# Second-layer attention scores from two fp32r parts on strips of 32 partitions instead of eight bf16 terms on 64

## The chip, the cores and the metric

One core of one Trainium2 chip runs the whole program. The metric is the device time of one execution in microseconds, given as the median of several runs. A profiled execution adds a trace of every engine: TensorE (PE, with its weight loads listed apart as PEld), VectorE (DVE), ScalarE (ACT), GpSimd (POOL) and the queue of SyncE (SP).

## The reference, cut to what matters

Two transformer-like layers run over 2048 tokens of width 128 (four batches of 512). Layer 0 has a linear attention and a mixture of eight experts with one chosen; layer 1 has a causal attention and a mixture of eight experts with two chosen. The change is in the scores of layer 1's attention:

```
q = q / (sqrt(sum(q*q)) + 1e-10);  k = k / (sqrt(sum(k*k)) + 1e-10)
q, k = rope(q), rope(k)                       # heads of 8 numbers
k = repeat(k, 4, axis=2)                      # 16 query heads share 4 key heads
scores = einsum('bhqd,bhkd->bhqk', q, k) / sqrt(8)
scores = where(causal, scores, -1e30);  attn = softmax(scores)
out = einsum('bhqk,bhkd->bhqd', attn, v) @ w_o
```

Queries and keys are fp32, and the sum over 8 numbers has to keep close to fp32 accuracy. A head is only 8 wide, so the kernel lays several products of parts of a number one below the other in the contraction rows of one matmul.

## The kernel before, in words

Each engine has its own program, written out by hand, and waits on semaphores; instructions of one engine run in the order in which they are written. Layer 1's attention works in 16 groups `gi` (four batches `b` times four key heads `g`). Each group has five score tiles `t` (list `TILES`): two tiles of two blocks 512 columns wide, two of four blocks (384, 384, 128, 128), one of four blocks of 256. Blocks alternate between two PSUM banks.

`score_tile` (L1046 to L1063) computes a tile on PE: at L1059 one matmul for each block, from `kT` (weights) and `qT` (moving), then at L1062 one bf16 matmul for each block that adds the causal mask. ACT takes the exponential of the tile at L801, and `pv_step` (L1077) multiplies by the values. `o_transposes` (L1089), `divide` (L1522, L1524, on DVE), `ao_transposes` (L1095), `wo_matmuls` (L1101) and `wo_add` (L1531, on DVE) finish a group or a batch.

How a batch gets its `qT` and `kT`: PE computes q, k and v in two pieces `("qkv", b, i)` (L1029), DVE copies them out (`take_qkv`, L1433 to L1438), and four DVE steps follow: `pack_norm` (L1451 to L1457), `pack_rotate` (L1465 to L1468), `pack_split` (L1472 to L1476: three bf16 parts s1, s2, s3 of each number) and `pack_lay` (L1484, L1491, L1493: 8 terms of 8 numbers for every query head, and the same for every key head, twice, since two heads share 128 rows). Then PE transposes six pieces `("tr", b, j)` (L1039 for q, L1044 for k, eight bf16 transposes each), and ACT copies each out of PSUM (L702 for q, L706 for k).

The order is set by three lists. `FIRST` holds the pieces of batch 0, ahead of the loop over groups. `BEHIND[gi, t]` puts a later piece behind a score tile: ("tr", 2, 5), for example, stands at (7, 3). `PACK[gi, t]` says where DVE takes a pack step: batch 2's at (4, 0), (4, 4), (5, 0) and (5, 1), batch 3's at (6, 2), (6, 4), (7, 0) and (7, 4). Within one (gi, t), DVE takes `divide(gi - 1)` (at t = 3) and `wo_add` ahead of pieces and pack steps. `pack_lay(b)` waits until the last transpose piece of batch b - 1 has read `qpack` and `kpack`.

Ahead of the loop, DVE does `pack_norm` to `pack_lay` for batch 0, then two `shared_add` (L504), `layer_norm1(1, 1, CPB)`, `finish0(3)` and `layer_norm1(2, 2)` (L1341, L1191 to L1200, and L1361 to L1363); while it does so, GpSimd splits the second layer's expert weights in `split_experts` (L612, L614, L619). The routing of layer 1 (pieces "logits" at (1, 4) and "ranks" at (2, 3), `place(1)` at (2, 4)) releases 32 indirect DMAs of GpSimd that scatter token rows into expert order (L623). After group 7 (`BLOCKS_AFTER`) the engines run the expert blocks of layer 1: SP loads the first sorted blocks once all scatters have landed (L346), PE waits for `p_set`, `o_out`, `ao_set` and the block's load, transposes a block (L444), ACT copies it (L390), DVE subtracts (`x_low`, L515), and PE multiplies in fp32r (L457). Then come groups 8 to 15.

Of the kernel before, what the change touches and what calls it, by code (L numbers as in the profile page):

```python
# [6 lines left out]
F32 = mybir.dt.float32  # L7
BF16 = mybir.dt.bfloat16
# [21 lines left out]
NORM_EPS = 1e-10  # L30
TERMS = 8
VW = 32
# [53 lines left out]
def build(nc, x_d, wq_d, wk_d, wvT_d, wfc_d, gamma_d, beta_d, gate_d, shg_d, shu_d, shd_d,  # L86
# [3 lines left out]
    def sb(name, shape, dt=F32):  # L90
        return ctx.enter_context(nc.sbuf_tensor(name, shape, dt))
# [4 lines left out]
    with ctx:  # L96
# [33 lines left out]


        arenaA = sb("arenaA", [P, 12288])
        Ks = arenaA[:, 0:4096].rearrange("p (c k) -> p c k", c=CPB)
# [4 lines left out]
        pT = arenaA[:, 0:4096].rearrange("p (r n) -> p r n", n=1024)  # L138
        qT = arenaA[:, 4096:8192].bitcast(BF16).rearrange("p (t u n) -> p t u n", t=2, n=N)
        kT = arenaA[:, 8192:10240].bitcast(BF16).rearrange("p (t g n) -> p t g n", t=2, n=N)  # L140
        xnT1 = arenaA[:, 10240:12288]
# [12 lines left out]
        tB = arenaB[:, 1280:1920]  # L154
        qpack = arenaB[:, 2048:4096].bitcast(BF16).rearrange("p (h t d) -> p h t d", t=TERMS, d=HD)
        kpack = arenaB[:, 4096:5120].bitcast(BF16).rearrange("p (h r t d) -> p h r t d", r=2, t=TERMS, d=HD)
        s1 = arenaB[:, 5120:5440].bitcast(BF16)
        s2 = arenaB[:, 5440:5760].bitcast(BF16)
        s3 = arenaB[:, 5760:6080].bitcast(BF16)
        ao = arenaB[:, 6144:6656].rearrange("p (c n) -> p c n", n=D)  # L160
# [52 lines left out]
        def bank(i):  # L213
            return ps[:, i, :]
# [462 lines left out]
        def _(sc):  # L677
# [9 lines left out]
            def take_piece(piece):  # L687

                if piece[0] not in ("x", "tr"):
                    return  # L690
                sc.wait_ge(piece_ps, piece_no(*piece))
                b = piece[1]
                if piece[0] == "x":
                    nc.scalar.activation(xnT1[:, b * N:(b + 1) * N], bank(piece_bank(piece_no(*piece))),
                                         ACT.Copy).then_inc(piece_out, 1)
                    return
                j = piece[2]
                if j == 0 and b >= 2:
                    sc.wait_ge(s_ps, (b - 1) * G1 * NT)
                src = bank(piece_bank(piece_no(*piece))).bitcast(BF16)  # L700
                if j < CPB:
                    nc.scalar.activation(qT[:, b % 2, :, j * P:(j + 1) * P],  # L702
                                         src.rearrange("p (u n) -> p u n", n=P), ACT.Copy).then_inc(piece_out, 1)
                else:
                    k = 2 * (j - CPB)
                    nc.scalar.activation(kT[:, b % 2, :, k * P:(k + 2) * P].rearrange("p g (k n) -> p k g n", k=2),  # L706
                                         src.rearrange("p (k g n) -> p k g n", k=2, g=G1), ACT.Copy).then_inc(piece_out, 1)

# [110 lines left out]
        def _(pe):  # L819
# [186 lines left out]
            def fill_piece(piece):  # L1006
# [14 lines left out]
                elif piece[0] == "ranks":  # L1021
                    pe.wait_ge(onehot[1], 1)
                    last = count_ranks()
                elif piece[0] == "qkv":
                    _, b, i = piece
                    pe.wait_ge(piece_out, piece_no("x", b))
                    for k in range(2):
                        c = b * CPB + 2 * i + k
                        last = nc.tensor.matmul(dst[:, k * 192:(k + 1) * 192], xnT1[:, c * P:(c + 1) * P], wqkv[:],  # L1029
                                                start=True, stop=True)  # L1030
                else:
                    _, b, j = piece
                    if j in (0, CPB):
                        pe.wait_ge(packed, 2 * b + 1 + (j == CPB))
                    dst = dst.bitcast(BF16)
                    if j < CPB:
                        for u in range(H1 // 2):
                            two = qpack[:, j * H1 + 2 * u:j * H1 + 2 * u + 2].rearrange("p h t d -> p (h t d)")
                            last = nc.tensor.transpose(dst[:, u * P:(u + 1) * P], two, identb[:])  # L1039
                    else:  # L1040
                        for k in range(2):
                            for g in range(G1):
                                two = kpack[:, (2 * (j - CPB) + k) * G1 + g].rearrange("p r t d -> p (r t d)")
                                last = nc.tensor.transpose(dst[:, (k * G1 + g) * P:(k * G1 + g + 1) * P], two, identb[:])  # L1044
                last.then_inc(piece_ps, 1)

            def score_tile(n):
# [7 lines left out]
                for hh, kc, bk, col in TILES[t]:  # L1055
                    h = g * HPG + hh
                    rows = slice(64 * (h % 2), 64 * (h % 2) + 64)
                    w = N - kc * P
                    nc.tensor.matmul(banks[:, bk, col:col + w], kT[rows, b % 2, g, kc * P:(kc + 1) * P],  # L1059
                                     qT[rows, b % 2, h // 2, kc * P:N], start=(col == 0), stop=False)  # L1060
                for hh, kc, bk, col in TILES[t]:
# [100 lines left out]
        def _(v):  # L1162
# [306 lines left out]

            def pack_split(b):  # L1470

                link(V.tensor_copy(s1, tA))  # L1472
                link(V.tensor_tensor(tB, tA, s1, ALU.subtract))
                link(V.tensor_copy(s2, tB))
                link(V.tensor_tensor(tA, tB, s2, ALU.subtract))
                link(V.tensor_copy(s3, tA))  # L1476

            def pack_lay(b):

                if b >= 1:  # L1480
                    v.wait_ge(piece_ps, piece_no("tr", b - 1, 5))
                for part, t0, t1 in ((s1, 0, 3), (s2, 3, 6), (s3, 6, 8)):
                    src = part[:, 0:nq * HD].rearrange("p (h o d) -> p h o d", o=1, d=HD).broadcast_to([P, nq, t1 - t0, HD])
                    last = V.tensor_copy(qpack[:, :, t0:t1, :], src)  # L1484
                    if part is not s3:
                        tick(last)
                last.then_inc(packed, 1)
                for j, part in enumerate((s1, s2, s3)):
                    src = part[:, nq * HD:].rearrange("p (h o d) -> p h o d", o=1, d=HD)
                    m = len(range(j, TERMS, 3))  # L1490
                    tick(V.tensor_copy(kpack[:, :, 0, j:TERMS:3, :], src.broadcast_to([P, CPB * G1, m, HD])))  # L1491
                sync()
                V.tensor_copy(kpack[:, :, 1].rearrange("p h t d -> p h (t d)"),  # L1493
                              kpack[:, :, 0].rearrange("p h t d -> p h (t d)")).then_inc(packed, 1)

# [15 lines left out]

            pack_steps = (pack_norm, pack_rotate, pack_split, pack_lay)

# [76 lines left out]


# [25 lines left out]
```

## Time and profile before

| what | value |
|---|---|
| three runs | 505.43, 506.56, 506.51 us; median 506.51 |
| profiled execution, own time | 505.28 us |
| its span, first to last instruction | 503.5 us, so 1.78 us lie around it |
| PE busy | 416.5 us (83%), mean granted clock 0.939 |
| DVE, ACT, POOL busy | 322.4 us (64%), 238.2 us (47%), 141.2 us (28%) |

Times in a trace are microseconds from the first instruction. "Busy" of PE includes the latency of a matmul, so the cost of a PE group is read as the distance between the starts of two groups that follow without a wait. A bracket at the end of a row tells how long the engine sat idle just before, and who released it. The granted clock is given as a share of 2.4 GHz: 1.00 is 2.4 GHz and 0.50 is 1.2 GHz.

### The profile page before, as it was taken

What the parts mean: (1) busy time and instruction counts of PE and PEld (TensorE: products, weight loads), DVE (VectorE), ACT (ScalarE), POOL (GpSimd) and SP (SyncE); (2) the same over time, 40 slices, a digit from 0 to 9 for tenths busy, and PEclk for the clock granted to TensorE, in tenths of its full rate; (3) what the DMA queues carried; (4) which work ended last, traced back from release to release, by engine and by line L of the source; (5) the groups of instructions that cost most, each with busy time, mean ns of one, the idle gap of its engine ahead of it and who ended that gap; (6) DMA issues with size and microseconds to landing.
All of it is one profiled execution on the core that took longest, in us unless ns stands there. A gap on an engine that the chain in (4) does not pass through costs nothing.

```text
span 503.5 us, 9694 instructions
## 1 busy us (share of the span) xinstructions
PE 416.5 (83%) x3289; PEld 293.7 (58%) x3289; DVE 322.4 (64%) x946; ACT 238.2 (47%) x385; POOL 141.2 (28%) x135
## 2 busy tenths in 40 slices
PE   0897999999997998986603689886969999899995
PEld 0777769669674765866502345443548887555443
DVE  5941484789722665789799988685788777400072
ACT  2361340430524553251003655864766666589883
POOL 1200000005713000688285000277700000077700
PEclk9997999999998999999955778998999999999999
DMA  8990000000100221001700000011112323122212
GB/s 258 363 370 1 1 0 1 2 0 28 54 27 21 75 78 48 22 21 30 265 0 1 0 2 1 12 53 53 50 47 75 86 82 87 40 54 55 53 38 59
DMA packets 37672, 31.65 MB, mean 63 GB/s; under 512 B 4224, under 2 KB 35328, under 8 KB 37376
## 3 DMA queue, kind: packets, MB, share of 16 engines
q1 hardware_dynamic: 31616, 22.20, 13.9%
q0 software_dynamic: 3072, 6.30, 4.4%
q10 hardware_dynamic: 2944, 2.59, 1.7%
q8 instruction: 28, 0.46, 0.4%
q14 instruction: 12, 0.10, 0.1%
HBM read 18.75 MB, written 12.32 MB: 62 GB/s over the span
## 4 chain that ended last, share of the span: by engine, by line
PE 60%; DVE 28%; ACT 5%; issue 3%; DMA 2%; ACTq 0%; DVEq 0%
PE ps L824 7%; PE ps L1077 6%; PE ps L474 6%; PE ps L457 6%; PE ps L451 4%; PE ps L1059 4%; PE ps L957 3%; PE ps L1062 3%; PE ps L1000 3%; PE ps L466 3%; DMA arenaA<-in_wfc 2%; DVE arenaB L1484 2%; DVE arenaA L1407 2%; PE ps L968 2%; PE ps L444 2%
## 5 line engine op out<-in xcount | busy, mean ns | idle before, releaser
L801 ACT ACTIVATE arenaA<-ps 128x1024 f32<-128x1024 f32 x80 | 80.1, 1034 | 35.4 <-PE ps L1062 35.1
L629 POOL DMA_INDIRECT xs<-sorted_y,slot x32 | 31.2, 975 | 126.5 <-DMA sorted_y<-yb 117.8
L715 ACT ACTIVATE arenaA<-ps 128x1024 f32<-128x1024 f32 x32 | 32.8, 1025 | 70.0 <-PE ps L824 70.0
L1077 PE MATMUL ps<-arenaA,arenaC 128*32 128x256 f32 (+2 forms) x640 | 50.1, 410 | 0.0
L623 POOL DMA_INDIRECT sorted_x<-xn,slot x32 | 32.0, 1000 | 61.7 <-DVE slot L1297 52.2
L522 DVE TENSOR_TENSOR act<-sg,ps 128x256 f32<-128x256 f32 x62 | 26.1, 421 | 34.0 <-ACT sg L394 33.1
L474 PEld LDWEIGHTS ps<-experts,aT 128*128 128x128 f32 x248 | 34.7, 190 | 20.1 <-issue 18.9
L623 POOL DMA_INDIRECT sorted_x<-xs,slot x16 | 15.7, 984 | 105.4 <-DVE xs L1413 100.8
L474 PE MATMUL ps<-experts,aT 128*128 x248 | 39.1, 280 | 2.5 <-ACT aT L398 2.5
L824 PE MATMUL ps<-high,low 128*128 128x512 f32 x144 | 39.2, 411 | 0.0
L1059 PE MATMUL ps<-arenaA 64*128 64x512 bf16 (+3 forms) x256 | 33.7, 323 | 5.3 <-ACT arenaA L706 2.5
L394 ACT ACTIVATE sg<-ps 128x256 f32<-128x256 f32 x62 | 23.8, 384 | 23.7 <-PE ps L451 11.8
L702 ACT ACTIVATE arenaA<-ps 128x1024 bf16<-128x1024 bf16 x16 | 16.2, 1026 | 37.5 <-PE ps L1039 37.2
L398 ACT ACTIVATE aT<-ps 128x256 f32<-128x256 f32 x62 | 23.8, 384 | 21.3 <-PE ps L466 21.3
L957 PE MATMUL ps<-xn,arenaA 128*128 128x129 f32 x256 | 32.2, 291 | 1.7 <-DVE lg L1333 1.0
L1039 PE MATMUL ps<-identb,arenaB 128*128 128x128 bf16 x128 | 11.7, 249 | 25.6 <-DVE arenaB L1484 24.7
L957 PEld LDWEIGHTS ps<-xn,arenaA 128*128 128x128 f32 x256 | 31.7, 206 | 1.9 <-issue 1.9
L1062 PE MATMUL ps<-maskb,identb 128*128 128x128 bf16 x256 | 29.9, 233 | 0.0
L824 PEld LDWEIGHTS ps<-high,low 128*128 128x128 f32 x144 | 26.6, 189 | 5.6 <-issue 0.2
L1000 PEld LDWEIGHTS ps<-arenaB,arenaA 128*128 128x128 f32 x256 | 29.1, 192 | 0.3
L1000 PE MATMUL ps<-arenaB,arenaA 128*128 128x128 f32 x256 | 29.2, 275 | 0.0
L524 DVE TENSOR_TENSOR act<-act,ps 128x256 f32<-128x256 f32 x62 | 26.1, 421 | 2.1
(198 smaller groups left out, 848.4 us busy)
## 6 DMA issues: line engine op xcount, KB each, us to landing
experts<-in_experts SPq DMA_DIRECT2D x2, 3072.0 KB, 14.5
xb<-sorted_x SPq DMA_DIRECT2D x62, 64.0 KB, 1.8
sorted_y<-yb SPq DMA_DIRECT2D x62, 64.0 KB, 1.6
sorted_x<-zero SPq DMA_DIRECT2D x1, 2496.0 KB, 23.8
sorted_x<-zero SPq DMA_DIRECT2D x1, 1472.0 KB, 16.7
x<-in_x SPq DMA_DIRECT2D x4, 256.0 KB, 6.2
out_x<-x SPq DMA_DIRECT2D x4, 256.0 KB, 2.3
const<-in_const ACTq DMA_DIRECT2D x1, 640.0 KB, 10.6
```

The costliest lines, as they stand in the source:

```text
L457: out = nc.tensor.matmul(bank(2 + t % 2), x_part[:, t % 2, :].bitcast(F32R), w[:].bitcast(F32R)[:, bass.ds(at[t], GU)], start=first, stop= ...
L474: last = nc.tensor.matmul(bank(6 + t % 2)[:, 0:D], aT[:, t % 2, a * P:(a + 1) * P], experts[:, bass.ds(at[t] + (down0 + a * D), D)], start ...
L623: pool.indirect_dma_start(out=xs_dr[l][:, :], out_offset=bass.IndirectOffsetOnAxis(slot[l + k][:, c:c + 1], 0), in_=src(c), in_offset=None ...
L629: pool.indirect_dma_start(out=dst(c), out_offset=None, in_=y_dr[l][:, :], in_offset=bass.IndirectOffsetOnAxis(slot[l + k][:, c:c + 1], 0)) ...
L715: nc.scalar.activation(dst, pair_banks(n), fn).then_inc(unit_out, 1)
L801: nc.scalar.activation(pT[:, n % 4, :].rearrange("p (a n) -> p a n", a=2), pair_banks(n), ACT.Exp, scale=float(1.0 / np.sqrt(np.float32(HD ...
L824: out = nc.tensor.matmul(dst, lhs.bitcast(F32R), rhs.bitcast(F32R), start=first, stop=last)
L957: last = nc.tensor.matmul(dst, Ks[:, i, u * P:(u + 1) * P], xn[:, b * CPB + i, :], start=(i == 0), stop=(i == CPB - 1))
L1000: last = nc.tensor.matmul(bank(4)[:, i * D:(i + 1) * D], QT[:, b % 2, u, i * P:(i + 1) * P], kvw[:, u, :], start=(u == 0), stop=(u == PAIR ...
L1059: nc.tensor.matmul(banks[:, bk, col:col + w], kT[rows, b % 2, g, kc * P:(kc + 1) * P], qT[rows, b % 2, h // 2, kc * P:N], start=(col == 0) ...
L1062: last = nc.tensor.matmul(banks[:, bk, col:col + P], identb[:], maskb[:], start=False, stop=(hh, kc, bk, col) in TILES[t][-2:])
L1077: last = nc.tensor.matmul(bank(4 + gi % 2)[VW * hh:VW * hh + VW, q0:q1], v9[:, b * CPB + kc, g, :], pT[:, (gi * NT + t) % 4, c0:c0 + q1 - q0],
```

## The change

The numbers of a query or key head are split into two parts that fit the fp32r matmul format, high and low, instead of three bf16 parts. Three products (high by high, high by low, low by high) take 24 rows; each head gets a strip of 32 rows, so four heads share the 128 rows. `qT` and `kT` are fp32r and occupy the same SBUF addresses as before. DVE writes the parts straight into `qpack` and `kpack`; `pack_split` and `pack_lay` become `pack_q` and `pack_k`, at the same places of `PACK`, and the wait for the last transpose piece of batch b - 1 moves from the fourth step to the third. A transpose piece is four fp32 transposes instead of eight bf16 ones, and ACT copies 512 fp32 columns instead of 1024 bf16 ones. The columns of w_qkv are permuted ahead of the launch, so that the heads lie on their strips.

```diff
-TERMS = 8
+TERMS = 3
+STRIP = 32
...
-        qT = arenaA[:, 4096:8192].bitcast(BF16).rearrange("p (t u n) -> p t u n", t=2, n=N)
-        kT = arenaA[:, 8192:10240].bitcast(BF16).rearrange("p (t g n) -> p t g n", t=2, n=N)
+        qT = scores_in[:, 0:4096].bitcast(F32R).rearrange("p (t u n) -> p t u n", t=2, n=N)
+        kT = scores_in[:, 4096:6144].bitcast(F32R).rearrange("p (t u n) -> p t u n", t=2, n=N)
...
-                src = bank(piece_bank(piece_no(*piece))).bitcast(BF16)
+                src = bank(piece_bank(piece_no(*piece)))
...
                     if j < CPB:
-                        for u in range(H1 // 2):
-                            two = qpack[:, j * H1 + 2 * u:j * H1 + 2 * u + 2].rearrange("p h t d -> p (h t d)")
-                            last = nc.tensor.transpose(dst[:, u * P:(u + 1) * P], two, identb[:])
+                        for u in range(4):
+                            four = qpack[:, j * H1 + 4 * u:j * H1 + 4 * u + 4].rearrange("p h t d -> p (h t d)")
+                            last = nc.tensor.transpose(dst[:, u * P:(u + 1) * P], four, ident)
                     else:
...
+                        for u in range(4):
+                            c, pair = 2 * (j - CPB) + u // 2, u % 2
+                            four = kpack[:, c * G1 + 2 * pair:c * G1 + 2 * pair + 2].rearrange("p g r t d -> p (g r t d)")
+                            last = nc.tensor.transpose(dst[:, u * P:(u + 1) * P], four, ident)
...
                 for hh, kc, bk, col in TILES[t]:
-                    h = g * HPG + hh
-                    rows = slice(64 * (h % 2), 64 * (h % 2) + 64)
+                    strip = STRIP * (2 * (g % 2) + hh % 2)
+                    rows = slice(strip, strip + TERMS * HD)
                     w = N - kc * P
-                    nc.tensor.matmul(banks[:, bk, col:col + w], kT[rows, b % 2, g, kc * P:(kc + 1) * P],
-                                     qT[rows, b % 2, h // 2, kc * P:N], start=(col == 0), stop=False)
+                    nc.tensor.matmul(banks[:, bk, col:col + w], kT[rows, b % 2, g // 2, kc * P:(kc + 1) * P],
+                                     qT[rows, b % 2, 2 * (g // 2) + hh // 2, kc * P:N], start=(col == 0), stop=False)
...
-            def pack_split(b):
...
-            def pack_lay(b):
+            def pack_q(b):
 
                 if b >= 1:
                     v.wait_ge(piece_ps, piece_no("tr", b - 1, 5))
...
+                src = tA[:, 0:nq * HD].rearrange("p (h o d) -> p h o d", o=1, d=HD)
+                link(V.tensor_copy(qpack[:, :, 0:2, :].bitcast(F32R), src.broadcast_to([P, nq, 2, HD])))
+                V.tensor_tensor(qpack[:, :, 2, :].bitcast(F32R), heads(tA[:, 0:nq * HD]), qpack[:, :, 0, :],
+                                ALU.subtract).then_inc(packed, 1)
+
+            def pack_k(b):
+
+                src = tA[:, nq * HD:].rearrange("p (h o d) -> p h o d", o=1, d=HD)
+                link(V.tensor_copy(kpack[:, :, 0, 0:3:2, :].bitcast(F32R), src.broadcast_to([P, CPB * G1, 2, HD])))
+                link(V.tensor_tensor(kpack[:, :, 0, 1, :].bitcast(F32R), heads(tA[:, nq * HD:]), kpack[:, :, 0, 0, :],
+                                     ALU.subtract))
+                V.tensor_copy(kpack[:, :, 1, 0:TERMS].rearrange("p h t d -> p h (t d)").bitcast(F32R),
+                              kpack[:, :, 0, 0:TERMS].rearrange("p h t d -> p h (t d)")).then_inc(packed, 1)
...
-            pack_steps = (pack_norm, pack_rotate, pack_split, pack_lay)
+            pack_steps = (pack_norm, pack_rotate, pack_q, pack_k)
...
+def heads_on_strips(w):
+
+    q = w[:, 0:H1 * HD].reshape(D, 2, 2, 2, 2, HD).transpose(0, 1, 3, 2, 4, 5).reshape(D, H1 * HD)
+    return np.concatenate([q, w[:, H1 * HD:]], 1)
```

## Rows read from the trace of the kernel before

**Rows 1.** Page, part 4: the chain that ended last, share of the span by engine.

```profile
PE 60%; DVE 28%; ACT 5%; issue 3%; DMA 2%; ACTq 0%; DVEq 0%
```

**Rows 2.** Window of groups 8 to 15: busy us by engine (x instructions), PE clock, DMA share, GB/s.

```profile
437.00:500.00 63.00, 59.26 (x696) 30.36 (x696) 15.70 (x56) 50.52 (x58) 30.60 (x32) 0.97 0.18 49
```

**Rows 3.** Timeline, first pack: start, us, engine, line, operation [idle before, releaser].

```profile
254.03 2.80 POOL L614 TENSOR_TENSOR low<-experts,high 128x1024 fp32r<-128x1024 f32 x1
254.66 2.51 DVE L1472 CAST arenaB<-arenaB 128x640 bf16<-128x640 f32 x1
...
265.45 5.91 DVE L1484 COPY arenaB<-arenaB 128x1536 bf16<-128x1536 bf16 x3
...
268.99 2.10 POOL L619 COPY experts<-experts 128x2048 f32<-128x2048 f32 x1
...
276.07 0.17 DVE L1184 SCALAR_TENSOR_TENSOR nt<-ny,nv 128x8 f32<-128x8 f32 x1
...
291.11 1.65 PE L1029 MATMUL ps<-wqkv,arenaA 128*128 128x192 f32 x4 [3.59 <-DVE arenaC L1438]
```

**Rows 4.** Timeline, the pack of batch 2 and what waits behind it.

```profile
340.26 0.49 DVE L1472 CAST arenaB<-arenaB 128x640 bf16<-128x640 f32 x1
...
340.79 0.83 DVE L1473 TENSOR_TENSOR arenaB<-arenaB 128x640 f32<-128x640 f32 x1
...
345.93 0.68 DVE L1531 TENSOR_TENSOR x<-x,ps 128x512 f32<-128x512 f32 x1
...
346.76 0.63 PE L1089 MATMUL ps<-const,arenaC 128*128 128x128 f32 x4 [4.03 <-DVE x L1531]
```

**Rows 5.** Groups by form, a DVE cast of 1024 columns: busy us, mean ns.

```profile
L1327 DVE CAST selb<-arenaC 128x1024 bf16<-128x1024 f32 x1 | 0.7, 687 | 0.0
```

**Rows 6.** Timeline of PE in group 15: a tile of four blocks, then its mask.

```profile
490.57 0.39 PE L1059 MATMUL ps<-arenaA 64*128 64x384 bf16 x4
490.89 0.40 PE L1062 MATMUL ps<-maskb,identb 128*128 128x128 bf16 x4
```

**Rows 7.** Chain of layer 0: six fp32r matmuls of 512 columns.

```profile
67.31 1.39 PE ps L824 x6
```

**Rows 8.** Timeline of PE: narrow fp32r matmuls; fp32 matmuls behind another tile shape.

```profile
42.59 0.25 PE L882 MATMUL ps<-gate_parts,high 128*128 128x8 f32 x1
...
43.26 0.25 PE L882 MATMUL ps<-gate_parts,high 128*128 128x8 f32 x1
...
479.10 1.16 PE L1101 MATMUL ps<-wo,arenaB 128*128 128x128 f32 x8
480.19 0.64 PE L1077 MATMUL ps<-arenaA,arenaC 128*32 128x256 f32 x8
```

**Rows 9.** Chain of group 2: four fp32 transposes; eight bf16 transposes.

```profile
313.81 0.44 PE ps L1089 x4
...
315.69 0.56 PE ps L1039 x8
```

**Rows 10.** Groups by form: ACT's copies out of PSUM.

```profile
L702 ACT ACTIVATE arenaA<-ps 128x1024 bf16<-128x1024 bf16 x16 | 16.2, 1026 | 37.5 <-PE ps L1039 37.2
...
L726 ACT ACTIVATE high<-ps 128x512 fp32r<-128x512 f32 x4 | 2.4, 590 | 0.0
```

**Rows 11.** Timeline: first of 32 scatters, first load, first expert block.

```profile
323.29 1.04 POOL L623 DMA_INDIRECT sorted_x<-xn,slot  x1 [52.20 <-DVE slot L1297]
...
366.83 7.49 SPq L346 DMA_DIRECT2D xb<-sorted_x  x7
367.04 0.62 PE L1044 MATMUL ps<-identb,arenaB 128*128 128x128 bf16 x8 [0.65 <-ACT arenaA L706]
...
370.99 0.41 PE L444 MATMUL ps<-const,xb 128*128 128x128 f32 x2 [1.90 <-DVE arenaB L1524]
...
372.47 0.48 DVE L515 TENSOR_TENSOR xbT_low<-ps,xbT 128x128 fp32r<-128x128 f32 x2
```

**Rows 12.** DMA issues of that stretch: KB each, median us from issue to landing.

```profile
xb<-sorted_x SPq DMA_DIRECT2D x6, 64.0 KB, 1.9
```

More of the change, by code:

```diff
@@ L129, in build @@
         wo = sb("wo", [P, D])
+        with nc.sbuf_tensor("arenaA_head", [P, 4096], F32), nc.sbuf_tensor("scores_in", [P, 6144], F32) as scores_in:
+            pass
         arenaA = sb("arenaA", [P, 12288])
@@ L154, in build @@
         tB = arenaB[:, 1280:1920]
[L155 to L159, printed above, removed]
+        qpack = arenaB[:, 2048:4096].rearrange("p (h t d) -> p h t d", t=STRIP // HD, d=HD)
+        kpack = arenaB[:, 4096:5120].rearrange("p (h r t d) -> p h r t d", r=2, t=STRIP // HD, d=HD)
         ao = arenaB[:, 6144:6656].rearrange("p (c n) -> p c n", n=D)
@@ L706, in take_piece @@
                     nc.scalar.activation(kT[:, b % 2, :, k * P:(k + 2) * P].rearrange("p g (k n) -> p k g n", k=2),
-                                         src.rearrange("p (k g n) -> p k g n", k=2, g=G1), ACT.Copy).then_inc(piece_out, 1)
+                                         src.rearrange("p (k g n) -> p k g n", k=2, g=2), ACT.Copy).then_inc(piece_out, 1)
             unit_n = [0]
@@ L1034, in fill_piece @@
                         pe.wait_ge(packed, 2 * b + 1 + (j == CPB))
-                    dst = dst.bitcast(BF16)
                     if j < CPB:
-                        for u in range(H1 // 2):
-                            two = qpack[:, j * H1 + 2 * u:j * H1 + 2 * u + 2].rearrange("p h t d -> p (h t d)")
-                            last = nc.tensor.transpose(dst[:, u * P:(u + 1) * P], two, identb[:])
-                    else:
[L1041 to L1044, printed above, removed]
+                        for u in range(4):
+                            four = qpack[:, j * H1 + 4 * u:j * H1 + 4 * u + 4].rearrange("p h t d -> p (h t d)")
+                            last = nc.tensor.transpose(dst[:, u * P:(u + 1) * P], four, ident)
+                    else:
+                        for u in range(4):
+                            c, pair = 2 * (j - CPB) + u // 2, u % 2
+                            four = kpack[:, c * G1 + 2 * pair:c * G1 + 2 * pair + 2].rearrange("p g r t d -> p (g r t d)")
+                            last = nc.tensor.transpose(dst[:, u * P:(u + 1) * P], four, ident)
                 last.then_inc(piece_ps, 1)
@@ L1468, in pack_rotate @@
                 link(V.tensor_tensor(tA, tA, tB, ALU.add))
-            def pack_split(b):
[L1472 to L1476, printed above, removed]
-            def pack_lay(b):
+            def pack_q(b):
                 if b >= 1:
                     v.wait_ge(piece_ps, piece_no("tr", b - 1, 5))
[L1482 to L1494, printed above, removed]
@@ L1601 @@
         t(L0_attn_gamma), t(L0_attn_beta), t(L0_ffn_gate_w), t(L0_ffn_sh_gate), t(L0_ffn_sh_up), t(L0_ffn_sh_down),
-        t(np.concatenate(expert_columns(a(L0_ffn_rt_gate), a(L0_ffn_rt_up), a(L0_ffn_rt_down)), 2).reshape(P, -1)), t(L1_attn_w_qkv), t(L1_attn_w_o),
+        t(np.concatenate(expert_columns(a(L0_ffn_rt_gate), a(L0_ffn_rt_up), a(L0_ffn_rt_down)), 2).reshape(P, -1)), t(heads_on_strips(a(L1_attn_w_qkv))), t(L1_attn_w_o),
         t(a(L1_ffn_Wg).T),
```

## The prediction, on record before the run

> **What bounds the kernel now.** I read the chain that ended last first: PE carries 60% of the span and DVE 28% [rows 1], so the kernel changes its bound from stage to stage, and the stage decides what an edit is worth. I then read the windows and timelines of the second layer. Four stretches matter.
>
> The first pack (244 to 291 us) is DVE's. GpSimd splits the expert weights at the same time, and the two engines take turns: the cast at L1472 starts 0.6 us after a GpSimd operation of 2.80 us and lasts 2.51, until just after that one ends; the three copies of L1484 last 5.91 together [rows 3]. In batch 2, without GpSimd's arithmetic, the same cast takes 0.49 [rows 4]. PE then stands 3.59 us until DVE has taken the next q, k, v piece at 291.1 [rows 3].
>
> Groups 0 to 7 (291 to 371 us) mix PE, ACT and DVE. The clearest DVE stall is in batch 2's pack: `wo_add` (L1531) is queued behind it, and PE waits 4.03 us for it [rows 4]. Beside these groups GpSimd issues 32 scatters, from 323.29; SP's first load can be issued only at 366.83, and PE starts the first expert block at 370.99 [rows 11].
>
> The expert blocks (371 to 437 us) are not touched. Groups 8 to 15 (437 to 500 us) are PE's: 59.26 of 63 us busy at a granted clock of 0.97, against 50.52 of ACT and 15.70 of DVE [rows 2].
>
> **A score tile.** Only the distance of starts tells its cost. The tile of four blocks starts at 490.57 and its mask at 490.89: 0.32 us [rows 6]. Per bank it streams 512 columns, 0.213 us at 2.4 GHz, so the two strips run side by side (one behind the other they would need 0.43), and 0.107 is the change of tile shape with the first weight load. In the new format six matmuls of 512 columns follow each other in 1.39 us, 0.232 each [rows 7], 0.018 more than 0.213. The weight load costs more: fp32r matmuls of 8 or 16 columns have nothing to stream, yet six starts lie 0.67 us apart, 0.112 each [rows 8]. That shows when a load is exposed: eight fp32 matmuls with full loads, behind another tile shape, take 1.09 us [rows 8]; eight times 0.112 is 0.90, so 0.19 is left, where the bf16 tile had 0.107. Fp32r strips are not in this trace. Bounds of the tile: 0.107 + 0.232 = 0.34 if strips overlap as now and loads are no dearer; 0.107 + 2 x 0.232 = 0.57 if the two strips line up. I take the exposed load of the fp32 row, 0.20 + 0.232 = 0.43, as it is the only row with this load behind a change of shape. So a tile costs d = 0.11 more (0.02 to 0.25), and there are 80 tiles, all alike since each streams 512 columns a strip.
>
> **Transposes and copies.** A piece goes from 0.56 to 0.44 us on PE [rows 9], 0.12 less. ACT's copy goes from 1.03 to 0.59 [rows 10], 0.44 less in 24 pieces; it counts only where PE or ACT's next exponential waits for it, as at 367.04, where PE waited 0.65 for such a copy [rows 11].
>
> **DVE's pack.** The five split and seven lay operations take 5.7 us in batch 2 (340.26 to 345.93) [rows 4]. The new ones: a copy of 1024 columns, 0.69 by the cast of that size [rows 5], or 1.3 by twice the 512-column operation of 0.68 [rows 4]; a subtraction of 512, 0.68; three operations of 128 to 384 columns, 0.9 in all by the 0.49 of 640 columns as their top; 0.04 between each two (0.53 from L1472 to L1473, less 0.49). Sum 2.5 (to 3.1): 3.2 us less (2.6 at worst). I take the cast, as it too has one SBUF input and fp32.
>
> **The first pack, in turns with GpSimd.** There, 12 operations of DVE become five. If each waits out one GpSimd operation, they use the five turns of L1472 to L1476 and end about where L1484 starts in the rows, at 265.4, instead of at 272.3. But GpSimd goes on until 271.09 [rows 3], and the two `shared_add` and the layer norm behind the pack now meet it: one two-input addition waits until GpSimd's last copy is about to start (268.99) and takes 0.7, so that copy ends at about 271.7; the statistics (one input) pass beside it, and the operation that started at 276.07 [rows 3] starts behind it, at 271.7. Gain a = 4.4 us. If small operations wait too, 3.8; if the new copies pass without waiting, 5.1. All that follows up to 291.1 is DVE work in a row, so PE's L1029 moves by the same.
>
> **Up to the routing.** Between 291 and the rank counts at 314, PE does ten tiles: + 10 d = 1.1; three transposes give back 0.36, and ACT's shorter copies, where PE waits for one, some 0.5; 0.9 in all. The routing, and with it the first scatter, comes a + 0.9 - 10 d = 4.2 us earlier.
>
> **Where the other gains go.** Behind 314, pack 2 is 3.2 us shorter, which takes most of the 4.03 us stall. `pack_q(3)` meets a new wait: at (7, 0) it stands ahead of `divide(6)` and waits until PE has transposed ("tr", 2, 5), which stands at (7, 3) and in the rows runs from 367.04 to 367.6 [rows 11]; its predecessor `pack_split(3)` waited for nothing there. DVE gets to it about 1.1 us too early, which eats a third of this pack's 3.2 us; `divide(6)`, which PE awaits ahead of the blocks, still ends 0.7 earlier. The attention path would reach the expert blocks some 8 us earlier: 4.2 + 3.2 + 0.7, with ACT's copies against the tiles. It can't start them: SP loads only when all scatters have landed, and from the first scatter (323.29) to the load (366.83) it takes 43.5 us, of which nothing changes [rows 11]; the load lands 1.9 later [rows 12], at 368.7, and PE started at 370.99. So the blocks start 4.2 + 2.3 = 6.5 us earlier, and PE waits for the scatters where it waited for DVE. In the first block DVE's subtraction stood behind the lay, 1.5 us behind PE's transpose (370.99 to 372.47) [rows 11]; up to 0.7 of that goes, of which I count 0.2, as PE comes out of a wait. 6.7 in all.
>
> **Groups 8 to 15.** PE bound, 40 tiles: + 40 d = 4.4. Six pieces give 0.7 on PE, ACT's shorter copies about 0.5: + 3.2 us.
>
> **Sum.** - 6.7 + 3.2 = - 3.5 us; in general - 9.0 + 50 d. Against the profiled execution's own 505.28 (span 503.5) that is 501.8; its own time lies 1.2 below the median of 506.51, within the runs' 505.43 to 506.56, so I say 502. A measurement of this kernel tells about 0.3%, 1.5 us, from no change; 0.3% faster needs d below 0.15, 0.3% slower d above 0.21.
>
> **Rivals.**
>
> Loads hidden, d = 0.02: the loads of two strips start side by side and the bf16 row has only 0.107 around them. - 9.0 + 1.0 = - 8.0, 497.3 us. Against it stands the 0.19 of rows 8. Chance 0.20. The Trainium skill ("TensorE: Matmul & The Clock Gate", Part 3: Packing small matmuls) says that matmuls on distinct row strips start about 4 ns apart and a pack costs one matmul's duration. By that rule the sum would be that of this rival; the overlap of the 64-row strips, 0.32 us, agrees, and no row shows it for fp32r.
>
> Strips in line, d = 0.25: the tile at L1059 takes 0.57, and groups 8 to 15 pay + 8.8 while the blocks start only 5.3 earlier. + 3.5, 508.8 us, slower; it decides from d = 0.18. For it speaks the load of 0.112 for each matmul, four a tile; against it, that bf16 strips overlap and fp32r streams at one column a clock on the full array. Chance 0.22. The same page of the Trainium skill (sections "LDWEIGHTS" and "Weight-path perf modes") puts a weight load of 128 columns at 107 ns and keeps the fast load, in theory a quarter of that for one-byte and half for two-byte weights, to formats other than fp32. An estimate by it: 53 ns more for each of the 16 loads of a group, if none is hidden, is 0.17 a tile and a sum near zero.
>
> The gain of the first pack is lost: if statistics and small operations take turns with GpSimd as well, DVE is at the layer norm only when GpSimd ends, at 271.1 instead of 272.2, and a = 1. The sum is - 0.1, 505.2, no change. For it: no row has statistics beside GpSimd's arithmetic; against it: only casts, copies and two-input operations are seen to take turns. Chance 0.12.
>
> The change doesn't do what it says, as the format runs like plain fp32: rows 8 have 1.09 us for four such products of 128 columns (two instructions each), so a tile would cost about 1.0, d = 0.7, near 530 us. Layer 0 runs fp32r at 0.232 for 512 columns [rows 7]; chance 0.01. The forecast keeps 0.45.
>
> **Range and chances.** The range takes in loads hidden with a small rest (496) and strips in line (509). Faster by over 0.3%: hidden loads, 0.20, and 0.43 of the forecast's 0.45: 0.63. Within 0.3%: the lost gain, 0.12, the forecast's upper edge, 0.02, and strips that overlap in part, 0.01: 0.15. Slower: 0.21 of strips in line and 0.01 of the plain format: 0.22. The forecast's own range is 499 to 504.
>
> **What the changed profile would show.** Starts of L1059 and of the mask 0.43 us apart (0.34 or 0.57 for the rivals). The first transposes of q at about 259 instead of 271.5, the first score tile at about 267.5, PE's L1029 at 286.7. In batch 2, the stall before L1089 under 1 us. First scatter at 319, and PE's first block transpose released by the load, not by DVE. `pack_q(3)` waiting for L1044. Groups 8 to 15 longer by 3 us than before.
>
> **What would make it wrong.** A granted clock of 1.2 GHz in groups 8 to 15, where PE is the bound, would cost tens of us; before, it stood at 0.97 there [rows 2], and strips of 24 rows are new. GpSimd's scatters drawn out by the fp32 copies would move the blocks back, and the two-part split may cost DVE more than a cast if its strided copies run at half the rate.

## The result, and the profile after the change

The changed kernel takes 508.12 us in the median of 20 runs (503.97 to 515.98); the kernel before, run beside it, 504.14 (20 runs, 502.22 to 507.41). The ratio is 1.0051, 95% interval 1.003 to 1.0071: slower by 2.6 us, where 3.5 us faster was forecast. Medians hold every execution; ratios, the microseconds taken from them and the mean granted clocks below leave out executions more than 1.5% slower than the fastest of their kernel, here six of the changed kernel's 20 and none of the other's. The profiled execution took 507.06, its span is 504.9 (before: 505.28 and 503.5).

The terms that were sized on DVE and on the warm tile came out as worked out. First the tile, in the timeline of TensorE (start, us, engine, line, operation), which answers to [rows 6]:

```profile
463.14 0.50 PE L1058 MATMUL ps<-scores_in 24*128 24x384 f32 x4
463.57 0.40 PE L1061 MATMUL ps<-maskb,identb 128*128 128x128 bf16 x4
```

The mask starts 0.43 us behind the tile, where it was 0.32. The two strips overlap, and d is 0.11.

The packs, in DVE's timeline: batch 0's, in turns with GpSimd, and batch 2's without it [rows 3, 4].

```profile
251.74 0.82 DVE L1467 TENSOR_TENSOR arenaB<-arenaB 128x640 f32<-128x640 f32 x1
252.59 1.41 DVE L1474 CAST arenaB<-arenaB 128x1024 fp32r<-128x1024 f32 x1
254.04 2.71 DVE L1475 TENSOR_TENSOR arenaB<-arenaB 128x512 fp32r<-128x512 f32 x1
256.67 1.12 DVE L1481 CAST arenaB<-arenaB 128x256 fp32r<-128x256 f32 x1
257.83 2.40 DVE L1482 TENSOR_TENSOR arenaB<-arenaB 128x128 fp32r<-128x128 f32 x1
260.27 1.08 DVE L1484 CAST arenaB<-arenaB 128x384 fp32r<-128x384 f32 x1
...
265.47 2.00 DVE L1208 TENSOR_SCALAR nv<-mv 128x8 f32<-128x8 f32 x1
...
267.71 1.74 DVE L1181 TENSOR_SCALAR ny<-nt 128x8 int32<-128x8 int32 x1
...
337.46 0.69 DVE L1474 CAST arenaB<-arenaB 128x1024 fp32r<-128x1024 f32 x1
338.19 0.69 DVE L1475 TENSOR_TENSOR arenaB<-arenaB 128x512 fp32r<-128x512 f32 x1
338.80 0.28 DVE L1481 CAST arenaB<-arenaB 128x256 fp32r<-128x256 f32 x1
339.12 0.29 DVE L1482 TENSOR_TENSOR arenaB<-arenaB 128x128 fp32r<-128x128 f32 x1
339.44 0.44 DVE L1484 CAST arenaB<-arenaB 128x384 fp32r<-128x384 f32 x1
```

Alone the five operations take 2.4 us (337.46 to 339.88). Beside GpSimd they end at 261.4, and small operations (L1208, L1181) wait for GpSimd too. Part of the lead is older than the change: in the kernel before the last rotation (L1468) started at 252.94, here at 251.74, 1.2 us earlier, and the first operation that differs at 254.66 [rows 3] and 252.59, 2.1 us earlier, as the rotation took 1.69 us there and 0.82 here.

Now where it was lost, in TensorE's timeline from the second q, k, v piece of batch 1 (L1029) to the rank counts (L830):

```profile
284.53 1.65 PE L1029 MATMUL ps<-wqkv,arenaA 128*128 128x192 f32 x4 [5.48 <-DVE arenaC L1437]
...
296.18 4.96 PE L1019 MATMUL ps<-wg,arenaA 128*128 128x8 f32 x32
301.07 0.66 PE L1076 MATMUL ps<-arenaA,arenaC 128*32 128x128 f32 x8
301.65 0.79 PE L1058 MATMUL ps<-scores_in 24*128 24x512 f32 x2
302.38 0.39 PE L1061 MATMUL ps<-maskb,identb 128*128 128x128 bf16 x2
...
310.89 0.61 PE L1061 MATMUL ps<-maskb,identb 128*128 128x128 bf16 x4
311.29 0.99 PE L1088 MATMUL ps<-const,arenaC 128*128 128x128 f32 x4
312.12 0.22 PE L830 MATMUL ps<-ohb,trib 128*128 128x128 bf16 x1
```

The piece comes 6.6 us earlier than in [rows 3], the rank counts only 2.0 (312.12, before 314.09). Behind the logits (L1019) TensorE works without a gap for 11 us, and everything takes the time it takes at 1.2 GHz: the mask starts 0.73 behind its tile, a mask of four takes 0.61 instead of 0.40. The windows say the same (columns as in [rows 2]): first the kernel before, then the changed one.

```profile
302.00:314.00 12.00, 11.64 (x120) 7.14 (x121) 10.33 (x29) 6.59 (x9) 0.00 (x0) 0.86 0.01 1
314.00:336.00 22.00, 19.72 (x229) 9.53 (x227) 14.37 (x60) 17.04 (x20) 9.96 (x10) 1.00 0.09 29
336.00:348.00 12.00, 6.09 (x60) 3.38 (x60) 10.78 (x23) 4.22 (x6) 9.01 (x9) 0.97 0.16 50
433.00:446.00 13.00, 10.52 (x90) 5.72 (x88) 2.80 (x9) 8.50 (x11) 4.81 (x5) 0.87 0.17 46
```

```profile
302.00:314.00 12.00, 12.00 (x80) 6.36 (x79) 4.67 (x20) 5.78 (x7) 0.00 (x0) 0.58 0.01 1
314.00:336.00 22.00, 19.73 (x204) 10.86 (x202) 15.47 (x58) 15.13 (x20) 11.38 (x11) 1.00 0.10 31
336.00:348.00 12.00, 12.00 (x96) 6.82 (x92) 5.63 (x15) 6.39 (x8) 9.21 (x10) 0.72 0.17 53
433.00:446.00 13.00, 11.94 (x88) 6.51 (x88) 0.84 (x3) 7.85 (x10) 7.10 (x8) 0.74 0.16 45
```

Three stretches lost granted clock: 0.86 to 0.58 behind the logits, 0.97 to 0.72 in group 5, 0.87 to 0.74 at the start of group 8. In the middle one TensorE no longer waits 4 us for DVE; it is busy throughout [rows 4], but at a clock of 0.72.

The first scatter and the first expert block (timelines), which answer to [rows 11]:

```profile
321.30 1.04 POOL L623 DMA_INDIRECT sorted_x<-xn,slot  x1 [51.88 <-DVE slot L1296]
...
362.33 0.71 DVE L1474 CAST arenaB<-arenaB 128x1024 fp32r<-128x1024 f32 x1 [0.63 <-PE ps L1043]
...
367.10 0.99 PE L444 MATMUL ps<-const,xb 128*128 128x128 f32 x2 [3.44 <-DMA xb<-sorted_x]
```

The blocks now wait for the load, 45.8 us behind the first scatter, and `pack_q(3)` waits for TensorE's transposes (L1043).

By stage, in the profiled executions (before, after; the forecast's own steps in brackets): to the q, k, v piece at L1029 291.11 and 284.53, - 6.6 (- 4.4); from there to the first scatter 32.18 and 36.77, + 4.6 (+ 0.2); to the first block 47.70 and 45.80, - 1.9 (- 2.3); to group 8's first tile 66.67 and 67.58, + 0.9 (- 0.2); to the end 65.84 and 70.22, + 4.4 (+ 3.2). The sum is + 1.4 where - 3.5 stood.

### The profile page after: what moved, and what is told of

Same layout as the page of the kernel before. It is cut to its first block, busy times and chain, and to the rows that moved or that the text cites. A ratio compares the mean times of both kernels' runs of the same rounds, so it can differ in the third digit from the quotient of the medians.

```text
span 504.9 us, 9470 instructions
## 1 busy us (share of the span) xinstructions
PE 431.5 (85%) x3189; PEld 310.4 (61%) x3193; DVE 308.2 (61%) x918; ACT 230.1 (46%) x385; POOL 142.4 (28%) x135
## 4 chain that ended last, share of the span: by engine, by line
PE 62%; DVE 21%; POOL 6%; issue 5%; DMA 3%; ACT 2%; ACTq 0%; DVEq 0%; POOLq 0%
PE ps L824 8%; POOL sorted_x L623 6%; PE ps L457 6%; PE ps L474 6%; PE ps L1076 6%; PE ps L1058 5%; PE ps L451 4%; PE ps L957 3%; PE ps L1061 3%; PE ps L1000 3%; PE ps L466 3%; DMA arenaA<-in_wfc 3%; PE ps L444 2%; DVE arenaA L1406 2%; PE ps L968 2%
## 5 line engine op out<-in xcount | busy, mean ns | idle before, releaser
L1076 PE MATMUL ps<-arenaA,arenaC 128*32 128x256 f32 (+2 forms) x640 | 51.4, 419 | 0.0
L623 POOL DMA_INDIRECT sorted_x<-xn,slot x32 | 33.1, 1035 | 61.3 <-DVE slot L1296 51.9
L1058 PE MATMUL ps<-scores_in 24*128 24x512 f32 (+3 forms) x256 | 43.7, 401 | 3.0 <-ACT scores_in L706 1.5
L1058 PEld LDWEIGHTS ps<-scores_in 24*128 24x128 f32 x256 | 22.3, 202 | 24.6 <-issue 16.9
L957 PE MATMUL ps<-xn,arenaA 128*128 128x129 f32 x256 | 31.1, 284 | 1.7 <-DVE lg L1332 1.0
L1513 DVE RECIPROCAL rsum<-ps 128x16 f32<-128x16 f32 x16 | 4.1, 257 | 45.3 <-PE ps L1088 45.2
L957 PEld LDWEIGHTS ps<-xn,arenaA 128*128 128x128 f32 x256 | 30.5, 200 | 1.9 <-issue 1.9
```

The lines of the kernel that those rows point to most:

```text
L623: pool.indirect_dma_start(out=xs_dr[l][:, :], out_offset=bass.IndirectOffsetOnAxis(slot[l + k][:, c:c + 1], 0), in_=src(c), in_offset=None ...
L957: last = nc.tensor.matmul(dst, Ks[:, i, u * P:(u + 1) * P], xn[:, b * CPB + i, :], start=(i == 0), stop=(i == CPB - 1))
L1076: last = nc.tensor.matmul(bank(4 + gi % 2)[VW * hh:VW * hh + VW, q0:q1], v9[:, b * CPB + kc, g, :], pT[:, (gi * NT + t) % 4, c0:c0 + q1 - q0],
```

## The experiments

The theory to be tested: DVE's gain and the warm tile are as sized, and the rest went to stretches in which TensorE is granted 1.2 GHz. Rivals: DVE's gain was worth less; the tile costs more in place than 0.11; or it is the format rather than the row count, or the narrow logits, that keeps the clock down.

**DVE's part put back** (e1_split_kept):

```diff
 def pack_q(b):
+    link(V.tensor_copy(s1, tA))
+    link(V.tensor_tensor(tB, tA, s1, ALU.subtract))
+    link(V.tensor_copy(s2, tB))
+    link(V.tensor_tensor(tB, tB, s2, ALU.subtract))
+    link(V.tensor_copy(s3, tB))
```

> The changed kernel with the five bf16 split operations put back on DVE in front of each pack; nothing reads what they write. Pack of batch 2 from 2.3 us back to about 5.2, score tile unchanged at 0.43. If DVE's shorter pack is worth what the forecast gave it (4.4 us at the first pack, 3.2 at the second, of which the blocks' start takes what the scatters allow): PE's second-batch q, k, v piece (284.5 us in the changed kernel) comes about 4 us later, the first scatter (321.3) 3 to 4 later, the time is 3.5 to 4.5 us above the changed kernel, 1.010 to 1.017 of the kernel before. If the shorter pack is worth little, because other work hid it or the scatters cap it: within 1.5 us of the changed kernel.

Measured: 516.05, ratio 1.0227 (1.0192 to 1.0262), 11.4 us above the kernel before, 8.8 above the changed one: DVE's time is worth twice what was expected here. The first scatter is 5.2 later (326.52), but the first block 12.1 (379.17): SP issued the load at 369.29 already, TensorE was at the last values until 375.5, and then waited 3.69 for no DMA. Here the attention path, with batch 3's longer pack in it, came last and not the scatters.

**DVE's part alone** (e2_bf16_short_pack):

```diff
-pack_steps = (pack_norm, pack_rotate, pack_split, pack_lay)
+pack_steps = (pack_norm, pack_rotate, pack_q, pack_k)   # qpack, kpack stay bf16
```

> The kernel before (bf16 matmuls on 64 rows, bf16 transposes) with the changed kernel's five pack operations, written as three of the eight bf16 terms; the other five terms are zeros that ACT writes once, in a stretch in which it idles, so the scores have less precision. Score tile 0.32 us. This is DVE's part of the change without TensorE's. If the gain of DVE was as sized and TensorE gave it back: q, k, v piece of the second batch near 285.5, stretch at 1.2 GHz behind the logits no longer than the 3.5 us of the kernel before, first scatter 4 to 5 us earlier (318 to 319), time 0.983 to 0.988 of the kernel before. If DVE's gain is lost on the way whatever the tile (in the routing chain, or in the scatters): first scatter within 2 us of 323.3 and time 0.994 to 1.0.

Measured: 496.48, ratio 0.9836 (0.9805 to 0.9866), - 8.3 us, as the first theory had it. The stretch at 1.2 GHz behind the logits was 6.5 us here (301.5 to 308.0), not the 3.5 expected, with 64 rows. The forecast's - 9.0 at d = 0 holds 2.1 us for transposes and copies (0.9 up to the routing, 1.2 in groups 8 to 15) that this kernel does not have, so its figure for DVE alone is - 6.9. DVE's part is not what failed: 8.3 and 6.9 differ by no more than the interval (1.5). The rest of the change cost 10.9 us, not 3.4 (5.5 less 2.1).

**Bf16 on the new strips** (e3_bf16_strips):

```diff
-qT = scores_in[:, 0:4096].bitcast(F32R)...
+qT = scores_in[:, 0:2048].bitcast(BF16)...   # kT alike
```

> The changed kernel with ACT's copies of the transposes written in bf16, so that the score matmuls are bf16 on the same strips of 32 with the same 24 rows; the second parts lose precision. This parts the format from the row count. If the fp32 format makes both the dearer tile and the longer stretch at 1.2 GHz (its weight load is exposed): tile back at 0.32 us, stretch at 1.2 GHz behind the logits 3 to 5 us instead of 11, first scatter 3 us or more earlier than the changed kernel's, time 0.983 to 0.988 of the kernel before. If 24 rows on four strips hold the clock down: tile 0.32, but 8 us or more at 1.2 GHz behind the logits, and time 0.992 to 0.997.

Measured: 499.99, ratio 0.9918 (0.9887 to 0.995), - 4.1 us, with a tile of 0.32 (460.41 to 460.73). It falls between the two readings: the fp32 format costs 6.7, but 4.2 of the 10.9 stay with a bf16 tile. The stretch at 1.2 GHz behind the logits was 8.5 us (299.7 to 308.2), and the mean granted clock 0.921 (eight runs), where the 64-row kernel had 0.938 (six).

**The rows alone** (e6_rows24of64):

```diff
-rows = slice(64 * (h % 2), 64 * (h % 2) + 64)
+rows = slice(64 * (h % 2), 64 * (h % 2) + 3 * HD)
```

> The bf16 kernel with the short pack, its score matmuls reading 24 of the 64 rows of a strip (the other rows hold zeros, so the result stays). Format, weight load, transposes and DVE are those of that kernel: only the row count differs. The bf16 strips of 24 rows were 3.5 us slower than it at a mean granted clock of 0.921 instead of 0.938, and differ in the rows, in the strips of 32 and in the fp32 transposes. If the row count holds the clock down: mean granted clock 0.915 to 0.927, time 499 to 500, 0.989 to 0.992 of the kernel before. If it is the transposes or the layout: clock 0.935 to 0.94 and 496 to 497, 0.982 to 0.986.

Measured: 500.51, ratio 0.992 (0.9891 to 0.995), - 4.0 us; the rows alone cost 4.3 us (within some 2 us, by the two intervals), and what e3 has besides (strips of 32, fp32 transposes, shorter copies) nothing that shows within the same 2 us. The mean granted clock is 0.925 (0.916 to 0.933; with 64 rows 0.923 to 0.948, so single executions overlap). Of the 4.1 us between the two profiled executions 3.2 lie in groups 8 to 15. At the start of group 8, windows of the 64-row kernel, then of the 24-row one:

```profile
432.00:442.00 10.00, 9.32 (x109) 4.61 (x110) 0.55 (x2) 7.96 (x9) 5.98 (x7) 1.00 0.16 41
```

```profile
432.00:442.00 10.00, 9.06 (x65) 4.25 (x63) 0.56 (x3) 6.68 (x7) 5.43 (x6) 0.57 0.18 47
```

Both come out of the same wait (0.69 us for DVE, L530) into the same instructions. With 64 rows the tiles keep 2.4 GHz:

```profile
432.10 0.39 PE L1062 MATMUL ps<-arenaA 64*128 64x512 bf16 x2 [0.69 <-DVE yb L530]
432.43 0.28 PE L1065 MATMUL ps<-maskb,identb 128*128 128x128 bf16 x2
432.64 0.39 PE L1062 MATMUL ps<-arenaA 64*128 64x512 bf16 x2
```

With 24 rows the clock falls and stays at 1.2 GHz until 443:

```profile
432.96 0.39 PE L1062 MATMUL ps<-arenaA 24*128 24x512 bf16 x2 [0.69 <-DVE yb L530]
433.28 0.38 PE L1065 MATMUL ps<-maskb,identb 128*128 128x128 bf16 x2
433.60 0.61 PE L1062 MATMUL ps<-arenaA 24*128 24x512 bf16 x2
434.14 0.39 PE L1065 MATMUL ps<-maskb,identb 128*128 128x128 bf16 x2
...
441.59 0.61 PE L1062 MATMUL ps<-arenaA 24*128 24x512 bf16 x2
...
444.67 0.39 PE L1062 MATMUL ps<-arenaA 24*128 24x512 bf16 x2
444.99 0.28 PE L1065 MATMUL ps<-maskb,identb 128*128 128x128 bf16 x2
```

At 2.4 GHz the tile is the same, 0.32 from tile to mask. Groups 8 to 15 take 68.2 us instead of 65.0. The rows that are left out held zeros, so it is the instruction's row count, not the data.

One pair of executions is no rule, though. The 64-row one was the slowest of e2, with a mean clock of 0.923 against 0.928 in the 24-row one, and from 290 to 370 us it had 0.88 against 0.91. So a mean over the whole execution does not order this pair. The other profiles without filled waits say how far the start of group 8 carries: in its first 12 us the two 64-row kernels had 1.00 (e2) and 0.86 (the kernel before), the seven executions with 24 rows 0.57 to 0.86; and with bf16 tiles groups 8 to 15 took 65.0 and 65.8 us with 64 rows, 66.6 (e3) and 68.2 with 24.

**Fp32 late only** (e7_fp32_late):

```diff
+qs, ks = (qT, kT) if b >= 2 else (qTb, kTb)    # bf16 views for batches 0 and 1
```

> The changed kernel with bf16 score inputs (less precise) for batches 0 and 1, groups 0 to 7, and the fp32 ones of the change for batches 2 and 3, groups 8 to 15. With bf16 throughout it took 500.0, with fp32 throughout 508.1: 8.1 us for 80 tiles at 0.11. By the forecast the 40 late tiles cost 4.4 and of the 40 early ones only ten count, 1.1: 504.4 here, 1.000 of the kernel before, and 2.6 of the 8.1 are then the lower clock of the early groups. If all 80 tiles are on the path and the clock plays no part: 504.0 as well, but with a granted clock in groups 0 to 7 no higher than the changed kernel's. If the late groups lose more to the clock than to the tile: 506 or more, 1.004.

Measured: 504.34, ratio 1.0007 (0.9979 to 1.0034), + 0.4 us: the late 40 tiles cost 4.5 against e3, the forecast's 4.4. The early 40 then cost 2.2 up to the changed kernel's + 2.6, where 1.1 was forecast; with the width of the intervals that is no difference. Of its two readings for 504 the run can't choose by time, and the profiles don't either: from 290 to 370 us the granted clock was 0.90 here and 0.85 in the changed kernel, but 0.85 also in e3, which has the same tiles there.

**Logits in two pieces** (e4_logits_halves):

```diff
-(1, 4): ("logits",),
+(1, 0): ("logits", 0), (1, 4): ("logits", 1),
```

> The changed kernel with the 32 logits matmuls of 8 columns in two pieces: batches 0 and 1 at group 1, tile 0, batches 2 and 3 where all stood, group 1, tile 4. All work is done. If the clock falls because of the run of narrow matmuls and the fp32 tiles only hold it down: the logits cost 1.6 us a piece at 2.4 GHz, the 11 us at 1.2 GHz (301 to 312) shrink to 4 or less, rank counts 3 to 5 us earlier (307 to 309 instead of 312.1), first scatter the same, time 3 us below the changed kernel, 0.997 to 1.001 of the kernel before. If the fp32 tiles lose the clock by themselves: 1.2 GHz for 8 us or more between 291 and 312 all the same, and time within 1.5 us of the changed kernel.

Measured: 508.33, ratio 1.0124 (1.0071 to 1.0178): no gain, if anything a loss (the intervals touch). The first half now runs inside the stretch at 1.2 GHz that begins with the q, k, v piece and costs 3.58 us for 16 matmuls:

```profile
285.56 1.65 PE L1029 MATMUL ps<-wqkv,arenaA 128*128 128x192 f32 x4 [5.52 <-DVE arenaC L1437]
287.14 0.79 PE L1058 MATMUL ps<-scores_in 24*128 24x512 f32 x2
...
292.11 3.58 PE L1019 MATMUL ps<-wg,arenaA 128*128 128x8 f32 x16
...
301.94 0.61 PE L1061 MATMUL ps<-maskb,identb 128*128 128x128 bf16 x4
...
304.96 1.95 PE L1019 MATMUL ps<-wg,arenaA 128*128 128x8 f32 x16
306.84 0.43 PE L1076 MATMUL ps<-arenaA,arenaC 128*32 128x128 f32 x8
```

That stretch lasts until 302.4, 17 us, mostly of tiles and values; behind the second half the clock stays up. From the piece to the rank counts it is 27.66 us, as in the changed kernel (27.59). The logits are one place where the clock is lost, not the cause; the wait ahead of L1029 is another.

**TensorE's waits filled** with matmuls of 512 columns that nobody reads, in the changed kernel (e8_after_wide), in the short pack with bf16 (e9_short_pack_wide) and in the kernel before (e10_before_wide):

```diff
+def wide(dst, count):
+    for _ in range(count):
+        nc.tensor.matmul(dst, identb[:], selb[:, 0:4, :]..., start=True, stop=True)
...
+if (gi, t) == (0, 3):
+    wide(bank(6), 20)            # 14 in e10
 if (gi, t) in BEHIND:
     fill_piece(BEHIND[gi, t])
...
+wide(bank(7), 14)                # 8 in e9, e10
 block_matmuls(pe, 1)             # and two in each of its last two steps
```

> The changed kernel with bf16 matmuls of 512 columns, whose result nobody reads, where TensorE waits: 20 ahead of the second q, k, v piece of batch 1 (a wait of 5.48 us), 14 ahead of the expert blocks (3.44 us), two in each of the last two steps of the blocks (0.6 us each). No work of the reference changes. If the gain was given back by the clock of 1.2 GHz behind these waits: tiles behind them at 0.43 us from the first on instead of 0.73, first scatter 1 to 3 us earlier (318.5 to 320.5), group 8 1 us shorter, time 3 to 5 us below the changed kernel, 503 to 505, 0.998 to 1.003 of the kernel before. If the clock falls again in the next narrow stretch, or the wide matmuls run into the work behind them: within 1.5 us of the changed kernel, or slower.

Measured: 504.69, ratio 1.0006 (0.9976 to 1.0036), 2.3 us below the changed kernel's first ratio; the intervals touch, so this gain alone is not clear of the noise. Mean granted clock 0.938, against 0.925.

> The bf16 kernel with the short pack and the same wide matmuls in the same three places (eight ahead of the blocks, where it waits 1.3 us). With its 64-row bf16 tiles the clock already stood at 0.938 in the mean. If the waits are what the clock falls in: another 1.5 to 3 us, 493.5 to 495, 0.978 to 0.982 of the kernel before. If the wide matmuls only take time, or it is the clock of other stretches: 496 to 498, 0.983 to 0.987.

Measured: 492.35, ratio 0.9765 (0.9734 to 0.9796), - 11.8 us, another 3.5 against e2, at a mean clock of 0.953. The timeline shows the mechanism (the first row holds 18 of the 20 wide matmuls):

```profile
278.77 4.05 PE L1055 MATMUL ps<-selb,identb 128*128 128x512 bf16 x18
284.24 0.92 PE L1035 MATMUL ps<-wqkv,arenaA 128*128 128x192 f32 x4 [1.42 <-DVE arenaC L1451]
285.09 0.39 PE L1069 MATMUL ps<-arenaA 64*128 64x512 bf16 x2
285.41 0.28 PE L1072 MATMUL ps<-maskb,identb 128*128 128x128 bf16 x2
```

The piece behind the filled wait takes 0.92 us, not 1.65 as in [rows 3], and the tiles run at 2.4 GHz from the first on. From the piece to the first scatter it is 29.6 us instead of e2's 33.0.

> The kernel before with wide bf16 matmuls in TensorE's waits: 14 ahead of the second q, k, v piece of batch 1 (a wait of 3.59 us), eight ahead of the blocks (1.9 us), two in each of the last two steps of the blocks. The same filling was worth 3 to 4 us to the changed kernel and 4 us to the short pack with bf16 tiles. If the clock behind these waits is a matter of the waits whatever the tile: 3 to 4 us here too, 500 to 501, 0.992 to 0.995 of the kernel before. If it pays only where the pack is short or the tiles have 24 rows: within 1.5 us.

Measured: 502.32, ratio 0.9929 (0.9904 to 0.9953), - 3.6 us: the waits cost the kernel before as much.

**32 rows** (e11_rows32, `rows = slice(strip, strip + STRIP)`) **and the change once more** (e12_change_again, no edit):

> The changed kernel with score matmuls of 32 rows, rows 24 to 31 zeros written once by ACT in a stretch in which it idles. Nothing else differs. Between 64 and 24 rows the bf16 tile lost 4.0 us. If the loss goes with the rows in proportion, eight of 40 rows are worth 0.8 us: 0.8 below the repeat of the changed kernel beside it. If rows do not matter to the fp32 tile: the same as the repeat within 0.5 us.

> The changed kernel once more, on the same chip as its neighbours. By its first runs 1.003 to 1.007 of the kernel before; with the steps added up (DVE's pack -8.3 us, 24 rows +4.2, fp32 format +4.5 in groups 8 to 15 and 2 to 4 before): 2.5 to 4 us above the kernel before, 506.5 to 508.

Measured: 506.73, ratio 1.0034 (1.0002 to 1.0065), and 509.27, ratio 1.0046 (1.0008 to 1.0083). The repeat confirms the result, and in its profile the two stages that came out longest against the forecast are 38.0 and 71.2 us, where they were 36.8 and 70.2. The two kernels don't differ by what their intervals can tell, so eight rows more are left open.

**A fourth wait filled** (e13_wide_four), e9 and, ahead of `ao_transposes(0)`:

```diff
+if (gi, t) == (5, 0):
+    wide(bank(7), 9)
```

> The bf16 kernel with the short pack and wide matmuls in TensorE's waits, with nine more ahead of the transposes of batch 0's attention output, group 5, tile 0 (a wait of 2.10 us). Behind that wait tiles ran at 0.61 us for two strips instead of 0.39 until 333.4 us, 4 us at 1.2 GHz. If the filled wait keeps 2.4 GHz: group 5 some 2 us shorter, but the blocks wait for the scatters, so 0 to 1 us in all: 491.3 to 492.4, 0.975 to 0.977. If the nine run into the work behind them: up to 1 us more.

Measured: 493.33, ratio 0.9762 (0.9731 to 0.9793): the same as e9. That agrees with blocks that wait for the scatters. E9 and e13 beat both kernels, with scores from three bf16 terms; of those that keep the precision, the kernel before with its waits filled (e10) does.

## Why the prediction was wrong

**What held.** The tile: 0.43, d = 0.11. The pack: 2.4 us where 2.5 stood. The first pack's gain: 6.6 us less the 1.2 to 2.1 that are older, 4.5 to 5.4, where 4.4 (3.8 to 5.1) was forecast. Small operations did wait for GpSimd, which was the lower bound's condition, but GpSimd ended at 269.43 instead of 271.09, mostly because it had begun earlier (251.78, before 252.91). The stall before the transposes of batch 2 is gone. The cap by the scatters, 45.8 us from first scatter to first block, and the new wait of `pack_q(3)` came as told. DVE's part alone was worth 8.3 where the formula has 6.9, and the late 40 tiles cost 4.5, where it has 4.4.

**What failed** is the step "Up to the routing", + 0.2 us from the q, k, v piece to the first scatter, which was + 4.6, and with it the same assumption in "Groups 8 to 15", + 3.2, which was + 4.4. The q, k, v piece came earlier than told (284.53, told 286.7), the first scatter later (321.30, told 319). Both steps price a tile at its distance of starts at 2.4 GHz and take the granted clock of the kernel before as given. The runs put in its place: 24 rows instead of 64 cost 4.3 us with an unchanged tile, DVE and format (e2 against e6), at a mean granted clock of 0.925 instead of 0.938. The other runs bear the means out: the six of the short pack with 24 rows and no filled waits stand between 0.921 and 0.926, the kernel before, with 64, at 0.933 to 0.937 beside them. As the clock has two levels, 0.013 of a 500 us span is 2 x 0.013 x 500 = 13 us more at 1.2 GHz, and half of that is lost where TensorE sets the pace: 4.3 lies within the 6.5 that this allows. That the rows cost the time is shown by a run; that they cost it by way of the clock rests on these means and on the start of group 8.

By ratios the whole adds up: DVE's pack - 8.3 (forecast - 6.9), transposes, copies and strips - 0.1 (- 2.1), fp32 tiles + 6.7 (+ 5.5), rows + 4.3 (nothing): + 2.6 instead of - 3.5. The rows are the one miss that is clear of the intervals, which are about 2 us wide to either side for each difference; the other three lie 1.2 to 2.0 from the forecast, and that the shorter transposes and copies did not give their 2.1 is not shown.

**The rivals.** Loads hidden and strips in line both fell with the 0.43. The Trainium skill ("TensorE: Matmul & The Clock Gate", Part 3: Packing small matmuls) has a pack on distinct row strips cost about one matmul's duration, which the prediction put at 0.34 us here; the trace does not agree with that for fp32r, 0.43. The groups of weight loads give the likely cause (busy us, mean ns), in the changed kernel and with bf16 on the same strips (e3):

```profile
L1058 PEld LDWEIGHTS ps<-scores_in 24*128 24x128 f32 x256 | 22.3, 202 | 24.6 <-issue 16.9 <-ACT arenaA L801 4.5 <-DVE x L504 1.0
```

```profile
L1058 PEld LDWEIGHTS ps<-scores_in 24*128 24x128 bf16 x256 | 8.6, 94 | 25.3 <-issue 16.4 <-ACT arenaA L801 5.5 <-DVE x L504 1.0
```

A load takes 202 ns instead of 94, and some of that may show between tiles. The lost gain of the first pack is refuted by 284.53. The right cause stood under "What would make it wrong", as a granted clock of 1.2 GHz and "strips of 24 rows are new", but for groups 8 to 15 alone, at a loose price (tens of us) and without a chance.

**What stays open:** by which way the row count acts on the clock, and whether the clock carries all of the 4.3 us; and whether the fp32 format by itself lowers the clock. Without filled waits the 24-row kernels stand between 0.921 and 0.926 in either format, which speaks against it, but e1, with longer waits for DVE, had 0.914. The early tiles' 2.2 instead of 1.1 is within the error.

## What to carry to other kernels

A matmul's price in this kernel was two numbers: its distance of starts, and what it did to the clock of what lay behind it. Read the granted clock by stage, in more than one profile, and when an edit takes rows out of matmuls, price the stretches that already stand at 1.2 GHz as longer. A stage that comes out of a wait of several us can pay for the wait twice (1.65 us for the q, k, v piece instead of 0.92), and matmuls that nobody reads, put into the waits, took 3.5 and 3.6 us off two kernels of this shape; the 2.3 off a third are not clear of the noise. Part an edit along its engines (here DVE's half, - 8.3, and TensorE's, + 10.9) before judging it whole.

## What the runs showed of the hardware that was not expected

Matmuls over 24 rows and over 64 rows take the same time at 2.4 GHz (0.32 us from tile to mask), yet the kernel with 24 took 4.3 us more, at a mean granted clock of 0.925 instead of 0.938; behind the same wait one profiled execution was granted 1.00 and the other 0.57 in the next 10 us. TensorE worked 11 us without a gap (301.07 to 312.12) and stayed at 1.2 GHz. An fp32r tile on two strips costs 0.11 us more than bf16 at 2.4 GHz and 0.19 more at 1.2 (0.73 against 0.54). DVE's operations of eight columns (L1208, L1181) stood 1.7 to 2.0 us while GpSimd worked.
